# A decoder layer on eight cores: the order of the steps on all five engines is exchanged for another

**Profiler page.** One profiled execution on the slowest core, in us unless ns is written; L12 is line 12 of the kernel. 1 busy time (PEld: TensorE's weight loads), 2 busy tenths in 40 slices (PEclk: granted clock), 3 DMA queues, 4 the chain that ended last, 5 costly groups with the idle time before them and its releaser, 6 DMA issues.

```text
span 438.5 us, 12191 instructions; the slowest of 8 cores (432.8 to 438.5 us)
## 1 busy us (share of the span) xinstructions
PE 399.6 (91%) x4854; PEld 342.0 (78%) x4854; DVE 338.4 (77%) x834; ACT 240.7 (55%) x489; POOL 216.3 (49%) x234
## 2 busy tenths in 40 slices
PE   5378878988999999999999989799999999998997
PEld 5257767756888888998889878688898789876886
DVE  5548799999688998879889888279876876676543
ACT  3435656864597468662866386354675553452332
POOL 6627568340567526734456444365156414501663
PEclk9778999999999999999999999899999999999999
DMA  7447355613422123222522024222410042002201
GB/s 201 131 101 206 85 152 137 174 38 87 157 62 63 50 63 122 56 75 56 160 60 62 27 62 116 44 71 78 137 59 14 28 118 52 2 28 97 98 1 48
DMA packets 43608, 37.03 MB, mean 84 GB/s; under 512 B 5408, under 2 KB 40608, under 8 KB 42528
## 3 DMA queue, kind: packets, MB, share of 16 engines
q1 hardware_dynamic: 43552, 36.26, 28.7%
HBM read 21.38 MB, written 2.16 MB: 54 GB/s over the span
## 4 chain that ended last, share of the span: by engine, by line
PE 61%; DVE 21%; DMA 7%; issue 4%; ACT 2%; SPq 2%; POOL 2%; DVEq 0%; ACTq 0%; POOLq 0%
PE gate_up_bank L1293 17%; PE down_bank L1293 10%; PE score_bank L1470 9%; PE setup_bank L1293 8%; PE out_bank L1498 5%; DVE top_score L1191 4%; PE out_bank L1293 4%; DMA x_halves<-in_wide 3%; PE score_bank L1293 2%; PE out_bank L1506 2%; DMA coef_rows<-coef_scratch_ffn 2%; DVE rotary_parts L1115 2%; SPq L679 2%; PE out_bank L1513 1%; DVE wide_lo L1007 1%
## 5 line engine op out<-in xcount | busy, mean ns | idle before, releaser
L1191 DVE TENSOR_REDUCE top_score<-score_bank 128x4 bf16<-128x512 f32 x126 | 84.6, 685 | 20.0 <-PE score_bank L1470 19.3
L962 ACT ACTIVATE probs<-score_bank 128x512 f32<-128x512 f32 x102 | 60.1, 597 | 34.0 <-PE score_bank L1470 31.8
L1293 PE MATMUL gate_up_bank<-xT_hi_ffn,wide_hi 128*128 128x256 f16 x280 | 76.7, 274 | 0.4 <-DVE gated L1246 0.4
L1293 PE MATMUL gate_up_bank<-xT_hi_ffn,wide_lo 128*128 128x256 f16 x280 | 76.5, 273 | 0.0
L1293 PE MATMUL gate_up_bank<-xT_lo_ffn,wide_hi 128*128 128x256 f16 x280 | 76.5, 273 | 0.0
L845 POOL TENSOR_TENSOR hidden_lo<-hidden,hidden_hi 128x512 f16<-128x512 f32 x35 | 40.6, 1161 | 65.3 <-ACT hidden_hi L1000 65.2
L839 POOL TENSOR_TENSOR hidden<-hidden,coef_rows 128x512 f32<-128x512 f32 x28 | 35.6, 1271 | 45.2 <-DVE hidden L1253 35.9
L812 POOL TENSOR_SCALAR_AFFINE_SELECT probs<-probs 128x512 f32<-128x512 f32 x64 | 42.2, 668 | 27.1 <-ACT probs L962 26.8
L823 POOL TENSOR_TENSOR rotary_parts<-rotary_parts 128x512 f32<-128x512 f32 x16 | 20.3, 1269 | 31.5 <-DVE rotary_parts L1115 31.5
L968 ACT COPY outT<-out_bank 128x512 f32<-128x512 f32 x32 | 18.7, 584 | 27.9 <-PE out_bank L1498 27.6
L1293 PE MATMUL down_bank<-down_hi,hidden_hi 128*128 128x256 f16 x112 | 30.9, 276 | 2.6 <-POOL hidden_lo L845 2.6
(11 more groups left out here) (300 smaller groups left out, 1173.2 us busy)
## 6 DMA issues: line engine op xcount, KB each, us to landing
coef_rows<-coef_scratch_ffn SPq DMA_DIRECT2D x7, 1024.0 KB, 5.0
x_in<-in_x SPq DMA_DIRECT2D x8, 256.0 KB, 3.4
ctxT_in<-in_ctxT SPq DMA_DIRECT2D x16, 128.0 KB, 3.6
x_again<-in_x SPq DMA_DIRECT2D x8, 256.0 KB, 3.0
q_packed_selfo<-self_qk_hi SPq DMA_DIRECT2D x64, 32.0 KB
k_packed_selfo<-self_qk_hi SPq DMA_DIRECT2D x32, 64.0 KB, 2.4
k_packed_crosso<-cross_qk_hi SPq DMA_DIRECT2D x32, 64.0 KB, 2.7
q_packed_crosso<-cross_qk_hi SPq DMA_DIRECT2D x32, 64.0 KB, 2.4
```

What stands on the lines that cost most here:

```text
L962: nc.scalar.activation(probs[s][:, g * HG:(g + 1) * HG, :], bank[:, :].rearrange("p (h q) -> p h q", h=HG), ACT.Exp, scale=SCORE_SCALE).th ...
L1191: nc.vector.reduce_max(top_score[s][:, heads:heads + HG], bank[:, :].rearrange("p (h k) -> p h k", h=HG), AX_X).then_inc(maxed[z][s].sem, 1)
L1293: last = mm(dst, a, b, start=(n == 1 and not opened), stop=(closes and n == 3 * len(pairs)), skip_group_check=True)
```

**Starting point.**

- time, median of 3 runs: 440.48 us (439.56 to 441.2)
- the profiled execution, its own time: 440.27 us
- its span (slowest core): 438.5 us
- spans of the eight cores: 432.8 to 438.5 us
- TensorE busy, on that core: 399.6 us (91%)
- VectorE busy: 338.4 us (77%)
- ScalarE busy: 240.7 us (55%)
- GpSimd busy: 216.3 us (49%)
- mean granted TensorE clock of the cores: 0.981 to 0.992

**Computes.**

```python
x = x + attn(layernorm(x))          # q = x W_q; lat = LN(x W_dkv); k, v = lat W_uk, lat W_uv; rope(q), rope(k)
                                    # 16 heads of 16: softmax(causal(q k^T / 4)) v, then W_o
x = x + xattn(layernorm(x), ctx)    # q = x w1^T + b1; k, v = ctx w2^T + b2, ctx w3^T + b3; 16 heads; w4, b4
x = x + ffn(layernorm(x))
# ffn: shared = (silu(x Wg) * (x Wu)) Wd
#      p = softmax(x router); the two highest of 8 experts keep p as coefficient, the others have 0
#      routed = sum_e coef_e * ((silu(x G_e) * (x U_e)) D_e);  returns routed + shared
```

**Patch.** All five strings of ORDER are replaced. Each new string has the same letters the same number of times, so each engine does the same steps with the same instructions, and only their order changes. Waits follow the data as before; the order in which a PSUM bank is handed on follows TensorE's new string. Counting steps that stand at another place: 71 of 109 on SyncE, 110 of 222 on GpSimd, 304 of 458 on ScalarE, 198 of 442 on VectorE and 469 of 763 on TensorE, mostly by fewer than five places.

```diff
--- before.py
+++ after.py
@@ -237,33 +237,33 @@
 
 ORDER = {
     SYNC: (
-        "IUWWIWIWIKKWWIKIWWZIIUXWIWIWKIXSTKSFDIICKISTKXSIDCFIFIKTSXSIDCFKIKFITXSSKDCIFFKKTXSSICFIKDFSTXSCFDFK"
+        "WUIWIWIWKKWIWIIZKWWIIUXWWKIIWIKSXSTFDCKIIKIITXSKSFDICFITXKSSFCDKIFSIIITXKSDFCFKIKTXSSIKCFFDSTXSCKFDF"
         "XCDFFGFGG"),
     POOL: (
-        "ZZZIZIIIZKZIIIIIIUVVKUVIUVUIIZIIZIXUVIIIUUKUVXVVIIIXIXIFFITTTTKFSSFSISIIFIFIIXFXFFTFTTTFSSSSIIFKIFFX"
-        "IIXFIFFFFFTTTTFSSISSIIFFIXFIFTFKIFXFTTTFFISFSSSIFIKIXFFFTFFFTTFFTIFSSXSSFXFFKFFFTTFXFTFTSSFSSFXFFFFF"
-        "FXFFFFGFFFGFGFGFGGFGFG"),
+        "ZZIZIIZZIKIZIIIIIVUVKUUIVVUIIZIIIZXUIIIUUVVUVIVIIXKXIIFFXITTTTKFSSFSSIIFIFIFIXFIXFFTTTTFSSSSIIFIFIFX"
+        "XFFIIFKTFFTFTTFSSSSIIFIIXFFIKIFFXTFFTTTFFISFSSSIFIXIXFFKFFFIFTTFFTTFSSSSFXFFFXFFFKTFFTTTSSFSSFXXFFFF"
+        "FFFFFFGFFGFFFGGFGGFGFG"),
     SCALAR: (
-        "WWIWWZIIWKWIIKIWIWUVIVKUVUVUIKVWWIUVIUIIUWUVXKVIWXIUIUVUVWUAVBAIBIVABWABTSBWASIITABXTSXSTFTKFFSFFKDF"
-        "TTTCTISDTSFDSFDSTIDTSCITFSTDCFCITCSTICSFFXTDTSXCFSKTSTTFKICTSDSFSFSDDCFDSFFCDCITSITCSCFTDFTICSIXDFFT"
-        "SXTTSFTFKSTFTCISDFSDSFTDSFIDKSDFTFCTSFCITCCTSFCFITISDXTFSCXFTDSTKTSFFTIFKDCSTSISDSDFDSDCFFITSCFTFCTD"
-        "CFSTCIIFXFTSTSCFXFTSFTDFSTFKTCSFSTSSFDFTCSFCTFSFCCSTKCTSXTFFSDXSDCFDFDDTSTFFDTTFCKSSSTSFSCDFFCTDSCFF"
-        "CDFCXDXCFFDFFDFDCFCFCDCCDDCDDFDCFFDFFGGFGFGFGGFFGGFFGGFGGG"),
+        "WWWIZWIKWIIIKWIWIWUVIKVUUVVUIKVWUIWVIUIIVUUXWIIWXVUIKUVUVAUIVBAWBVAIBWABTBSASTWBIAISXTXSTFFKFSTKFFFD"
+        "TTTCTSIDSTFSDFSTDDSTICITFCFSCTIDCSTISFFXCTXSCDTFSTKTTSTFICSTDSSFFDSKDFSDFFDCTICSITCCFFCDSIITTSXFTSFX"
+        "TCTSTDFFTKSFTIKCSDFSSDSTFFDSDCDFFTICSFTICCTSCDIISFFTXXSCFTSFTDKTTFFSTTFIDCSTSSDSDFDDSFFCITICFSFDTCKF"
+        "CSICTITFFSSXCFFTXSTDFTFSTTFKTCSFSSSFFTDTSCFFCSFTCCTSTCSXFFTXDCSDFDSDFDKTSFTFTDTFKCSSTSSFCSCTFFCDCSFD"
+        "FFCXXDCFFDDFFDFDCFCFCDCCDDCDDFCDFFDFFGFGGGFFGGFFGFGFGGFGGG"),
     VECTOR: (
-        "IIWWIWIIWIIWIIWIKIWIVIUVIWUIVUIVUKIKVIWVIUWIUVIVUIUXIUKXIVXWIUVIUXIVWIAUBAIUBIAWVBAVUBIVWXITSBAWXABT"
-        "SABXFSTFXSFTFKFFDCDDCDICFCIKIITFITITTSITIISTFSTXDSXSXCFSXICDSKCFDFCDFCKCDFCTDTDIFFFIISTIFSTISXTICTXD"
-        "SFTIXCFSDIXSSFKDCDCDKCDCFFCDFITFIFTFFISTITSTFITISXTXSCFXDSIXCSFSDIDKCDCFKCDCDITDCIFFTFIFITFSFFSTITSX"
-        "ITFSXDTCFXSSCFSXDFDDCCDCKCFFCFTDFTDFFFTTSKSFTSXTXSTXSCFSCSCXFCDCFDCCDDKFFDFDTFDFSFFSTSTXKXXCFCXFCCFC"
-        "CDCDFDDDDDFFFCFFCDFDFDCGGGGFGGFGFGFGGGGFGG"),
+        "IIWWIWIIWIWIIIIKIWWIVIUVIWUVIUIUVKIKVIWVIWUIVUIVUIUXIUKXIVXWIUVIUXIVWIAUIBAIUBAVBAVWVIBUIWXTSABXSBWA"
+        "TBAXFSTFXSFTFKFFDCDDCDICFCKIIITIFTITTSIISTFSTXSDXITXFSCXCSIDCSDKFFCDFDCKCFCDTDTIFFFTIIISFSTISIXTFXDT"
+        "SCTXSIFCSXIDSFKDDCCDKCDCFFCDFITFFITFFITSITSFISTIXSTCXFXIDSTCXSCIFKSDDCFDKCDCDICDTIFFTFITFIFSFFITSSXI"
+        "DTXFTCSTFSCXFSXSDFCCDDKCDCFFCFDTFDFTFFTSTKSFTSXTXSTXCSFCXSSFCDCCFCDCDKDFFDFDTFDFSFFSTKSTXXFXCXCCFCFC"
+        "CDCDFDDDDDFFFCFCFDFDFCDGGGGFGGFGFGFGGGGFGG"),
     TENSOR: (
-        "MMMMMMMIMIIIIIKMIKIVIUVVUUIVUVUIVUVUIVUKVVUVIUKIUVIVUUVVIUUIUXUIVXVUUVIVUIUAVUABAIUBBVAAVBIAABUVBBVA"
-        "BIBTSABAISBATXABSTXFSTKFFTFFDFSKCFFDFDCFDFCDFTFTCFTFCTFSIDTSIDTSFDSFITDFCSTITSDSTIFCFTDFCIFSCTFFSTCF"
-        "FCTXSDFFTXSCFFTKSCFFDSTCDKCTCDFCTIDFFCTSDFSDTFSFSDIDSCDFFFICFSDCFSDITFCSITCFFFCSTFIDCTFFFDFXSFFFTXFF"
-        "FTFSTFFTSKSTDCCDKDFCFDFCFDTCITCSDFSISFFDFTDFSFDICSDTFSFFTFCSIFTFCFSFTICFFFTSCITDCFXFDSCTFXFTFDSFKSTC"
-        "FDTFSFDFFCFKCTDCITDFFDCIDFCFSTSSDTSIDFCDSFFDISFFFSCDTFCFFTSFICFTCFSIDTFCXFFFCTFFSFFTFXSTFDFFSTFFFFFC"
-        "STDCDKDFCFFCFTCKCTSDFSTDSFFSDFFFCSTTCFSFFSFCTFCSFFSTCFFTXFSTCFXDSFFDFCDFSCFDFFSDTFFTCDFCFDFCTKTCDDFC"
-        "FSFFSTSDSTDCFSDTFFDFSFCFSDCKFCSTDFFFCDXFFCXFFCFFCFDFFFFCFFCDFCDFCFDCFFFDDDCFDCDFCDFFCDDCDDCFDCFFFFDF"
-        "DCDFFFFFFGFGGGGGFFFFGGGFFFFGGFGGGFGFGGFFFGFGGGFGGGGGGGGFFFFGGGG"),
+        "MMMMMMMMIIIIIIKMIKIVIUVVUUIVVUUIUUVVVUKVUIVKVIUVIVUIUUVIUUIVUUXIVXVUUVIVUIUVAUIBAAUVBBAAVBBAAVBIVABU"
+        "IBABTSABIASBTBXASXTSFTKFFFFFSTKDCFFDFDCFDFCDFTFTCFTFCTFSIDTSISDTFIDSTFFDSFCSTITFDCISTFCFSFCTFDISCTFF"
+        "SXFFCTXFFCTDSKCTSDTFFTSKCDTCDTFDCICFCFSDTFDSTSFFDSIDCSDFFFFIDFSDTICFSCFFSITCFFCIFCDSFFTXFFTFFTSXFFTC"
+        "FSTFFTDSKTFCSDDCKDFCFDFCFTICDTCSDFSIFSFFDSTFDFSDTCISDCFFFFTSFIFSTCFICDCISTCFFFSFXDFTFXFCFTSFCFFDTKTS"
+        "FFTFFTSDCFDKCTDICTDFCFDIDCFFSTSIDSTSDFDSCFDFFSFFICDSTFFFSFCFIDCTFCSIFCTDFFFTXCFSFFFFFSFTXFFTFSTFFTFS"
+        "CKTCDDFCFDFCFTCKDCTSFSDTSFFFSFFDCSTTSCFFFSFCFSTCFFTCSFFTXFFCSTXCDFFDFSDFFDFSDCFTDSFCTFFCFFCTFDTFCKDC"
+        "DFSFSTSDSDTCFSDTFFCFSCDFFCSKFDSTFCFFFXFCFXCDFFFCDFFFDFFCFFCDFCDFCFDCFFFDDDCFDCDFCDFFCDDCDDCFDCFFFDFC"
+        "FDDFFFFFGFFGGGGGFFFFGGGGGFFFFFFGGGGFGFGFFFFGGGGGGGGGGGGFFFFGGGG"),
 }
```

**After the run.** The edit saved 1.1% of the run time.

The kernel after took 435.63 us (median of 6 runs, 434.66 to 436.15), the one before 440.02 us beside it (6 runs, 439.3 to 441.2). The ratio is 0.9894, with a 95% interval of 0.9875 to 0.9914: 1.1% faster. Executions in a second, slower state, with a lower granted clock on the cores of a die, are left out of all ratios and of the means over the timed runs.

What follows compares the result with a forecast made beforehand. TensorE was taken to set the time, busy 399.6 of 438.5 us. Gains of 0.5 + 0.6 + 1.3 + 0.9 + 0.3 = 3.6 us, less 1.0 for new waits, left 2.6: from 440.5 to 437.9 us, range 433.5 to 443.0.

Steps and rivals of the forecast that it cites:

- No instruction changes, so the busy time stays and only the 38.9 us of idle time can move: On TensorE, whole span: busy 399.6 of 438.5 us taken as fixed, so only the 38.9 us standing idle could shrink.
- The first 110 us hardly change, 0.5 us at most, since their steps hardly move: Start of the kernel, 25.4 us idle, hanging on weights landing and the first block's chain: at most 0.5 us gained.
- Three waits of the steady part shrink by 2.8 us together, and new ones cost 1.0: TensorE after 110 us: hidden_lo 0.6, packed queries 1.3, probs 0.9 us gained; 1.0 us charged for buffers not yet free.
- the latent turns: Block 3: the latent turn stands 17 steps behind its projection instead of 9, worth 0.3 us or less.
- The wait for hidden_lo: First expert product of a block waits 2.6 us behind the coefficient broadcast; one more step between saves about 0.6 us.
- That for packed cross queries: Cross scores wait 1.3 us; in block 4 projection to scores grows from 20 to 23 steps, covering all of it.
- That for probs: Scores in the steady part wait 1.9 us for probs; spacing gives back perhaps half, counted as 0.9 us.
- New waits may cost more than the old ones: Steps moved later, such as out_turn of block 1, could add 3 us idle, giving 443.5 us; chance of slower 0.18.

**Why the forecast had the right sign and the wrong size.**

The forecast was 437.9 us, 2.6 us or 0.6% less than before; the kernel took 435.63 us, 1.06% less (0.86% to 1.25%). Four of its steps are judged here.

**No instruction changes, so the busy time stays and only the 38.9 us of idle time can move: this step failed.** On the slowest core the idle time is 38.3 us after and 38.9 before; the busy time fell from 399.6 to 394.6 us. On the mean core the span fell by 4.1 us, of which 1.4 were idle and 2.7 busy time. Busy time holds two things that an order of steps does move. One is the clock. By the traces' clock records a core spends 12.8 us at half clock before and 9.4 us after, on the mean, and the two slowest cores of before 17.1 us each, the slowest of after 10.2. The other is short waits. A product's row shows 0.27 us while its neighbours start 0.11 us apart (on core 0 of the kernel before, at 43.88 and 43.99 us), so a wait of up to some 0.16 us leaves no gap at all. Counting instead what stands between the starts of two matmuls beyond the median distance of that line and form, the mean core loses 84.2 us before and 80.2 after, more than twice the idle time of the profile: 2.4 us of the difference lie at full clock and 1.6 at half clock. The Trainium skill says in Perfetto Trace Analysis, section Identifying the Most-Contended Engine, that matmul busy share is no good measure of how near a kernel is to its limit, since pipelined instructions look smaller in the trace. The trace agrees that the share misleads; here a row is longer (0.27 us) than the distance to the next (0.11).

**The first 110 us hardly change, 0.5 us at most, since their steps hardly move: undersized.** Of TensorE's first 134 steps, those up to the expert coefficients of block 0, 72 stand at another place, by up to five places. With the new sequence up to there, 106 us, and the old one behind, the kernel took 438.44 us, 0.25% less (0.08% to 0.41%); the mean core gained 1.1 us and the slowest 1.6. It isn't the clock alone. In the old kernel, five of eight cores fell to half clock at 33 us after 5.5 us in which TensorE was busy for only 2.87 to 3.88. With the first 40 us of the new sequence alone that stretch was gone on every core, and TensorE was 1.1 us ahead at 40 us, yet the kernel took 439.88 us, no less than before within its interval: the old order behind it ran into waits of 0.4 to 0.8 us and lost 0.7 us of the lead in ten microseconds, and half clock came up at other places, 12.8 us in all as before. The lead is kept where the steps of 40 to 106 us are the new ones too. Eight more transposes in the old sequence, of which nothing is used, also removed the half clock at 33 us and gave 0.41% (0.16% to 0.66%), but three cores then had it at 61 or 62 us, and part of the gain came at places far behind. The split can be estimated from cores with the same mean granted clock: at 0.988, cores of the timed runs took 434.5 us in the kernel before (72 of them) and 433.9 with the new start (43), so that about half of the start's 1.1 us is not clock; the mean errors of 0.2 us make this a rough figure.

**Three waits of the steady part shrink by 2.8 us together, and new ones cost 1.0: the sum was near on the list of waits, by luck, as its terms were off, and it left a part out.** TensorE's listed waits (those over 0.15 us) from 110 us on fell from 9.9 to 7.7 us on the mean core, 2.2 us, where 1.8 net (with 0.3 for the latent turns, 2.1) had been forecast. The wait for hidden_lo, the low halves of the experts' hidden values, fell by 1.1 us (1.4 to 0.3), not 0.6. That for packed cross queries fell by 0.7 (1.2 to 0.5), not 1.3. That for probs, the exponentials of the scores, hardly moved on the slowest core (1.9 to 1.7), where half had been counted on. The four waits that grew most came to 2.1 us, not 1.0 for all: 0.6 us each for a score bank that ScalarE fills first and for x_in (the normed input), 0.5 for headsT_lo (the heads' output, low halves) and 0.4 for the cross values. Waits that the forecast didn't name went as well: 0.7 us for xT_lo_self, 0.4 for coef_ffn, 0.4 for normed_ffn. The middle of the kernel, block 1 to block 5, became 2.9 us shorter on the mean core, while the listed waits there fell by 2.1 us; the rest is time that rows call busy.

**New waits may cost more than the old ones: no.** The kernel with the new sequence from 106 us on alone took 436.87 us, 0.72% less.

**The main cause.** TensorE waits less for other engines and for transfers, most of all in the middle of the kernel. With the new order between the expert coefficients of block 1 and of block 5 alone (164 to 351 us) the kernel took 437.84 us, 0.69% less (0.24% to 1.15%), about two thirds of the gain, and its mean core 2.9 us less of the 3.5 us that the whole change gives. In the traces of three kernels with the new order there, this stretch takes 184.0 to 184.2 us with 3.6 to 3.9 us of listed waits; in four with the old order it takes 186.3 to 187.2 us with 5.7 to 6.2 us of them. It is not one wait. The largest single piece, TensorE's wait for the first routed expert's hidden values in block 3 behind the coefficient broadcast of 8 us, was taken out by itself: with nothing waiting for that broadcast the old order took 439.01 us, 0.30% less (0.01% to 0.58%); of the 1.4 us of waiting that this took off the mean core, 0.6 us were left as gain, since other waits came up. The rest is many waits of 0.1 to 0.7 us. What is shown is the place and the size of the gain, that the listed waits fall with it, and, barely clear of the noise, that one piece; that each of the others gives what its row says was only read from the traces.

The clock is the smaller part. At the same mean granted clock of 0.988, cores of the timed runs took 434.5 us before and 432.1 after (29 of them), 2.4 us less, where all cores together gained 3.5.

The slowest core gained more than the mean (4.8 us against 3.5 over the timed runs), since the cores lie closer together: the slowest was 3.1 us behind the mean before and 1.8 after. That goes with the start and with the clock: the distance was 2.6 us with the new start alone and 3.0 with everything but the start new. Over the timed runs, a mean granted clock under 0.986 stood on 47% of the cores before, 19% after, 24% with the new start alone and 51% without it. How the one makes the other is not settled.

**What to carry to other kernels.**

On an engine that is over 90% busy, don't take the busy time for fixed when only the order changes: look at the distance between the starts of its instructions and at the granted clock of each stretch, and not at the idle share alone. A head start that an order gains early is worth something only if the steps behind can use it; cut the two orders at common places and time the parts, which here added up to about the whole (0.25% and 0.72% against 1.06%). When a change takes away a stretch of half clock, look whether another has come up elsewhere. And put other chains' work between a product and the step that needs its copy back, as the values products and the turn here, where a wait of 0.70 us went.

**What the runs showed of the hardware.**

- A single wait of 2.34 us, with TensorE busy for 14.44 of the 14.45 us ahead of it, was followed 0.7 us after its end by 3.4 us at a granted clock of 0.5 on that core. The same wait of 2.20 us on one core of another kernel was followed by the same. Waits of 1.2 to 1.9 us at this place, on ten cores of three kernels, were not.
- The eight cores run the same program, and the slowest is 3.1 us behind the mean in the kernel before: the issue of four packing transfers at 25 us took 4.4 and 4.8 us on cores 1 and 3, the two that end last, and 2.5 to 3.3 us on the others, while the same weight load was under way on each. In the kernel after it took 2.5 to 3.1 us on all eight.
